# Query softmax attention with its norms in groups of four token tiles on three engines, and half of the first softplus inside the recurrent loop

## The diff under test

`GroupNorm` takes the place of `Norm` in `mamba_out` and `query_softmax_attention`. It works on groups of four tiles: DVE takes the statistics of a group, ACT makes 1/sqrt(v + eps) as exp(-0.5·ln(v + eps)) in two small instructions, DVE makes -mean·rstd, and ACT normalizes the four tiles with one instruction each. The groups are interleaved. In `mamba_out` POOL adds fn_b to x0, and ACT writes the first norm to PSUM; in `query_softmax_attention` POOL makes `base` = x + beta1 before the attention loop, the statistics and the first normalizing read PSUM directly (the copies of line 1881 are gone), the relu is one DVE instruction out of PSUM with its addition (no ACT instruction), and PE turns a group as soon as its affine step is made. In `mamba`, m = 2 and 3 of segment 0 are made at units 8 to 18, as in the others.

```diff
+class GroupNorm:
+    GT = 4
+    N = NT // GT
...
+    def statistics(self, eng, src, q, run):
+        for t in self.tiles(q):
+            eng.bn_stats(self.bn[:, t, :], src(t)).then_inc(self.stats[run], 1)
+        eng.wait_ge(self.stats[run], (2 * q + 1) * self.GT)
+        for t in self.tiles(q):
+            eng.bn_aggr(self.mv[:, t, :], self.bn[:, t, :]).then_inc(self.stats[run], 1)
+    def root(self, eng, q, run):
...
+        eng.wait_ge(self.stats[run], (2 * q + 2) * self.GT)
+        eng.activation(rstd, self.mv[:, q * self.GT:(q + 1) * self.GT, 1], ACT.Ln, bias=self.eps).then_inc(self.rooted[run], 1)
+        eng.wait_ge(self.rooted[run], 2 * q + 1)
+        eng.activation(rstd, rstd, ACT.Exp, scale=-0.5).then_inc(self.rooted[run], 1)
+    def shifts(self, eng, q, run):
+        at = slice(q * self.GT, (q + 1) * self.GT)
+        eng.wait_ge(self.rooted[run], 2 * q + 2)
+        eng.scalar_tensor_tensor(out=self.shift[:, at], in0=self.mv[:, at, 0], scalar=-1.0, in1=self.rstd[:, at],
+                                 op0=ALU.mult, op1=ALU.mult).then_inc(self.shifted[run], 1)
+    def normalize(self, eng, src, dst, q, run):
+        eng.wait_ge(self.shifted[run], q + 1)
+        for t in self.tiles(q):
+            eng.activation(dst(t), src(t), ACT.Identity, bias=self.shift[:, t:t + 1], scale=self.rstd[:, t:t + 1])\
+                .then_inc(self.normed[run], 1)
...
-        for m in range(M):
+        for m in range(M // 2):
             softplus(0, m)
...
-            if g > 0:
-                if p == 8:
-                    remainder(g, 2)
...
+            if p == 8:
+                remainder(g, 2)
...
 def mamba_out(sh):
+    def pool(eng):
...
+        eng.wait_ge(loaded, 48)
+        for q in range(Q):
+            rows = x0[:, q * gn.GT:(q + 1) * gn.GT, :]
+            eng.tensor_tensor(rows, rows, fb.unsqueeze(1).to_broadcast(wide), ALU.add).then_inc(based, 1)
...
     def scalar(eng):
+        for k in range(Q + 3):
+            if k < Q:
+                gn.root(eng, k, run1)
+            if 0 <= k - 1 < Q:
+                gn.normalize(eng, tile, spot, k - 1, run1)
+            if 0 <= k - 2 < Q:
+                gn.root(eng, k - 2, run2)
+            if 0 <= k - 3 < Q:
+                gn.normalize(eng, tile, tile, k - 3, run2)
...
     def vector(eng):
...
+        def affine(q):
+            gn.wait_normed(eng, q, run1)
+            eng.wait_ge(loaded, 48)
+            eng.tensor_tensor(group(q), group(q), fw.unsqueeze(1).to_broadcast(wide), ALU.mult).then_inc(scaled, 1)
+            eng.wait_ge(based, q + 1)
...
+            eng.tensor_tensor(sh.x[:, at, :], group(q), x0[:, at, :], ALU.add).then_inc(added, 1)
...
+            gn.statistics(eng, tile, q, run2)
...
 def query_softmax_attention(sh):
     def vector(eng):
...
+        def add_relu(n):
+            eng.wait_ge(s["affine"], n + 1)
+            for j in (2 * n, 2 * n + 1):
+                eng.wait_ge(s["f_done"], j + 1)
...
+                ins_ = eng.scalar_tensor_tensor(rows_o, ps[:, j, :].rearrange("p (t d) -> p t d", t=2), 0.0, rows_o, ALU.max, ALU.add)
+            did(ins_)
+            gn.statistics(eng, tile, n, runs[1])
...
+        for k in range(Q + 3):
+            if k < Q:
+                add_relu(k)
+            if 0 <= k - 1 < Q:
+                gn.shifts(eng, k - 1, runs[1])
+            if 0 <= k - 2 < Q:
+                second_affine(k - 2)
+            if 0 <= k - 3 < Q:
+                gn.shifts(eng, k - 3, runs[2])
...
     def tensor(eng):
...
-        eng.wait_ge(s["step"], AFFINE0)
-        tn.tensor(eng, lambda t, c: o[:, t, c * P:(c + 1) * P], t2, lambda e, t: None)
+        tn.tensor(eng, lambda t, c: o[:, t, c * P:(c + 1) * P], t2, lambda e, t: e.wait_ge(s["affine"], t // gn.GT + 1))
```

## The computation

```python
def _mamba(x, ...):                       # _L0_attn_ref: 4 blocks, each on a layer norm of x
    u, z = jnp.split(x @ in_w, 2, axis=-1)
    u = silu(conv(u))
    dbl = u @ xw
    dt = jax.nn.softplus(dbl[..., :DT_RANK] @ dtw + dtb)
    y = _selective_scan(u, dt, A, Bm, Cm, Dp)     # h = exp(dt*A)*h + dt*u*B ; y = h.C
    return (y * silu(z)) @ ow
...
def _L0_xattn_ref(Q, K1, K2, ...):
    ...
    out = Q_ + jnp.einsum('bqk,bkd->bqd', A, V_)  # A: softmax over the queries
    out = _layernorm(_merge_heads(out, B), g0, beta0)
    out = out + jax.nn.relu(out @ Wo + bo)
    return _layernorm(out, g1, beta1)
...
x = _layernorm(x + _L0_attn_ref(x, ...))          # _L0_attn_ref ends in _layer_norm(x, fn_w, fn_b)
x = _layernorm(x + _L0_xattn_ref(x, ctx_1024, ctx_1024, ...))
```

## Where the time went without the edit

| | us |
|---|---|
| median of 3 runs | 4878.37 |
| lowest, highest of the 3 | 4876.42, 4889.35 |
| the profiled execution | 4889.27 |
| its span in the profile | 4887.6 |
| PE busy in the span | 4027.9 (82%) |
| DVE busy | 3347.8 (68%) |
| POOL busy | 2261.5 (46%) |
| ACT busy | 1997.2 (41%) |

### One profiled run, no edit

One profiled execution on the slowest core, in us unless ns is written; L12 is line 12 of the kernel. 1 busy time (PEld: TensorE's weight loads), 2 busy tenths in 40 slices (PEclk: granted clock), 3 DMA queues, 4 the chain that ended last, 5 costly groups with the idle time before them and its releaser, 6 DMA issues. The chain is left out here.

```text
span 4887.6 us, 50670 instructions
## 1 busy us (share of the span) xinstructions
PE 4027.9 (82%) x16032; PEld 2220.7 (45%) x16032; DVE 3347.8 (68%) x5467; ACT 1997.2 (41%) x3277; POOL 2261.5 (46%) x1890
## 2 busy tenths in 40 slices
PE   5888888888888888849747887999968999967898
PEld 1233333333333333324422325888833444656898
DVE  4999999999999999984576654444445555054433
ACT  4666666666566666522223442111121444322100
POOL 6888888888888888920020111444330111000320
PEclk8999999999999999989977887999987999988899
DMA  2122221222222222210024311000042221000000
GB/s 79 60 66 79 65 71 62 67 79 71 66 67 76 65 71 67 70 48 3 1 89 48 47 19 44 27 26 27 1 109 83 44 52 24 9 15 0 26 18 31
DMA packets 223222, 240.90 MB, mean 49 GB/s; under 512 B 100481, under 2 KB 131516, under 8 KB 222716
## 3 DMA queue, kind: packets, MB, share of 16 engines
q1 hardware_dynamic: 222972, 237.82, 18.0%
HBM read 209.58 MB, written 25.69 MB: 48 GB/s over the span
## 5 line engine op out<-in xcount | busy, mean ns | idle before, releaser
L473 POOL TENSOR_TENSOR arena<-arena 128x512 f32<-128x512 f32 x1024 | 1279.7, 1271 | 289.3 <-DVE arena L760 282.2
L760 DVE TENSOR_TENSOR_SCAN arena<-psum,arena 128x512 f32<-128x512 f32 x1024 | 1271.4, 1242 | 91.1 <-POOL arena L473 50.7
L865 PE MATMUL psum<-arena,base 128*128 128x512 f32 x2048 | 1108.4, 641 | 270.0 <-DVE arena L735 264.4
L638 ACT ACTIVATE psum<-arena 128x512 f32<-128x512 f32 x1024 | 704.5, 689 | 772.9 <-DVE arena L760 769.6
L865 PEld LDWEIGHTS psum<-arena,base 128*128 128x128 f32 x2048 | 355.6, 196 | 909.2 <-DVE arena L735 752.2
L224 POOL TENSOR_TENSOR rounded<-arena,rounded 128x512 fp32r<-128x512 f32 (+2 forms) x181 | 315.3, 1748 | 803.0 <-DVE rounded L220 803.0
L735 DVE TENSOR_TENSOR arena<-arena,psum 128x512 f32<-128x512 f32 x1024 | 673.6, 658 | 0.0
L230 PE MATMUL psum<-rounded 128*128 128x256 f32 (+1 forms) x1728 | 561.4, 325 | 37.4 <-DVE arena L1650 17.9
L231 PE MATMUL psum<-rounded 128*128 128x256 f32 (+1 forms) x1728 | 560.8, 325 | 2.3 <-issue 2.3
L232 PE MATMUL psum<-rounded 128*128 128x256 f32 (+1 forms) x1728 | 559.9, 324 | 0.0
L1119 DVE TENSOR_REDUCE arena<-psum 128x1 f32<-128x512 f32 (+3 forms) x768 | 402.6, 554 | 194.7 <-PE psum L1182 133.3
(11 more groups left out here) (283 smaller groups left out, 5365.4 us busy)
## 6 DMA issues: line engine op xcount, KB each, us to landing
arena<-mb_b_rows SPq DMA_DIRECT2D x512, 256.0 KB, 3.1
arena<-L_ffn_w SPq DMA_DIRECT2D x34, 512.0 KB, 4.3
arena<-f_parts SPq DMA_DIRECT2D x96, 128.0 KB, 7.0
arena<-l_parts SPq DMA_DIRECT2D x96, 128.0 KB, 6.2
l_v<-arena SPq DMA_DIRECT2D x16, 512.0 KB, 3.5
arena<-l_v SPq DMA_DIRECT2D x32, 256.0 KB, 4.3
f_parts<-arena SPq DMA_DIRECT2D x24, 256.0 KB, 2.4
l_parts<-arena SPq DMA_DIRECT2D x24, 256.0 KB, 2.3
```

The costliest lines, as they stand in the source:

```text
L473: eng.tensor_tensor(drive[:, u % RD, :], dtu[:, g % 2, m, :], b_sb[:, v % RB, :], ALU.mult)\
L638: eng.activation(ps[:, DECAY + u % 2, :], dt[:, g % 2, m, :], ACT.Exp, scale=a_neg[:, g // 4 % 2, m, n:n + 1]).then_inc(decay_ready, 1)
L760: eng.tensor_tensor_scan(h[:, u % RH, :], ps[:, DECAY + u % 2, :], drive[:, u % RD, :], first, ALU.mult, ALU.add).then_inc(scanned, 1)
L865: mm = eng.matmul(ps[:, Y + u % 2, :], sh.ident, hc[:, u % RW, :], start=False, stop=n == NS - 1)
```

## Timing with the edit

Change in run time: -1.0%.

The changed kernel took **4831.7 us** (median of four runs, 4827.24 to 4836.37), the kernel before on the same chip 4877.4 (4872.52 to 4889.35). The ratio is 0.990 with a 95% interval of 0.9881 to 0.9919, so it is 0.8 to 1.2% faster. The prediction was 4836, range 4825 to 4850.

What follows compares the result with a forecast made beforehand. The prediction took all three touched places to be bound by DVE or something DVE waits for. Gains of 14.5, 1.3 and 26.5 us, standing one behind the other, add to 42.3: 4878.4 to 4836 us, range 4825 to 4850.

Steps and rivals of the forecast that it cites:

- A: Start of the recurrent loop: moving two softplus of segment 0 off the path gains 14.5 us, bounds 11 to 17.6.
- B: `mamba_out` in groups: gains 1.3 us, bounds from 4 us gained to 1.5 us lost.
- C: End of query attention in groups: gains 26.5 us, bounds 22 to 29.
- Line 701's share: Loop, unit 7 of segment 0: DVE's small instruction falls from 3.52 to about 0.6 us, 2.9 us less.
- by the row of 3.52 us it waits to the end of the run: `mamba_out`: DVE's two-SBUF-input `shifts` waits until POOL's whole run of additions ends, at 2166.8 us.
- The range of -1.3 to -3.7: `mamba_out`: its sum in us if a POOL instruction blocks DVE only for that one instruction, by the Trainium skill.
- POOL's second additions: The `base` additions beside PE's projections: hold up DVE's key products, costed at nothing, at most 10 us without cover.
- Gain eaten: Loop: a segment 0 unit waiting for something of fixed time takes back the start's 14.5 us; 4850 us, chance 5%.
- Shifts get through: `mamba_out`: DVE's shifts get in after each POOL instruction, gaining 2.4 us more; 4834 us, chance 8%.
- Low clock: End of query attention: PE's 27 us product takes up to 54 in the low clock; 4863 us at full price, 5%.
- Groups don't overlap: Both norm stages: each of 20 groups pays 2.8 us on the path, +36 us net; 4872 us, chance 3%.
- Tables: ACT in the norms: Ln, Exp and Identity each load their table, 60 loads, 77 us; 4913 us, chance 1.5%.

Runs made afterwards that it cites:

- pool16: Changed kernel with POOL's four additions of fn_b over four tiles made as sixteen over one tile, without gaps; line 217 took 0.74 us, `mamba_out` 35.7 us.
- early_rows: Changed kernel with x0, fn_w and fn_b loaded from the loop's last segment on, POOL's additions starting at the loop's end; 4864.3 us in one run, `mamba_out` 31.1 us.
- c_only: Kernel before with only the new end of query attention and POOL's base additions; ratio 0.9986 to the kernel before, that stretch 88.0 us.
- best: Changed kernel with segment 0's softplus at units 12 to 27, earlier loads, and POOL adding fn_b before the loop's end; 4814.1 us, ratio 0.9855 to the kernel before.
- after_again: The changed kernel, unaltered, measured again; 4840.2 us against 4880.6 for the kernel before, ratio 0.9915.
- c_table: c_only plus one ACT table load holding Ln and Exp ahead of the query stage end's first root; ratio 0.9952 to the kernel before, stretch 72.97 us.
- a_only: Kernel before with only the softplus of m = 2 and 3 of segment 0 moved to units 8 to 18; ratio 0.9967 to the kernel before.

## Afterwards

### Why the prediction was right, and where its steps were not

| | forecast | measured |
|---|---|---|
| A | -14.5 | -14.2 |
| B | -1.3 | -2.6 |
| C | -26.5 | -28.1 |
| sum | -42.3 | -44.9 |

The measured parts are from the profiles before and after; A has 1.6 us of a later start taken out of it.

**A.** POOL's first softplus began 1.6 us later in the profile after (53.96 against 52.35). Over the fourteen profiles it began between 52.2 and 54.7 us, early and late in both forms of the start, so this is counted to the spread and not to the change. Without it the first scan is 14.75 earlier, as forecast, and the loop 0.6 longer, which is within its spread. The 26.3 us from the softplus of m = 2 to unit 19's drive came out as 26.3 (79.76 to 106.08), the waits as 2.8 us where about 3 stood, unit 20's scan 39.1 us behind the first where 39.0 stood. Line 701's share, -2.9, came too, though the reason given for it holds only in part: the run of drives is broken, but why a run of drives excludes DVE is not known.

**B.** The step that failed is the one that said "by the row of 3.52 us it waits to the end of the run". One row was made into a rule, while fourteen rows of the same line (0.47 to 0.77 us) spoke against it. The one in segment 1, which the prediction took for the end of a run, is among them: POOL's line 452 follows that pair without a pause. That it did no harm was luck: line 217 met the last addition, where both readings give the same. The size was off by 1.3 us, of which its own terms give 1.1: fn_b landed 9.0 us behind the loop's end, not 9.3; an addition took 2.31 us, not 2.46, four of them on the path; the last eight tiles took ACT 4.0, not 4.2. The four other profiles of this code, at -1.9 to -2.1 us, are nearer to the forecast. The range of -1.3 to -3.7, which the prediction worked out from the Trainium skill's rule, holds all five, but so wide a range decides nothing here; pool16 and early_rows do.

**C.** Product 23.6 us behind the turning (24.2 forecast), 27.0 us long (27.0), and 21.0 us from its end to ACT's last row (22); the 0.6 and the 1.0 are what C gained beyond the forecast. The prediction held 1.5% against table loads because the order of the changed kernel has none, which is sound for that kernel. But it added C as a part by itself, and the price of C hangs on B having removed the Sqrt. That was not seen, the sum was right without it because all parts were in, and the expectation of c_only inherited the gap.

**POOL's second additions** did what was said: DVE's eight key products took 10.84 us instead of 5.77 and nothing waited for them. The +2.9 us of that stretch are 0.8 us that PE's key projections begin later behind the issue of the context load (17.2 against 16.4), and 2.0 from there to DVE's first maximum, where the granted clock was 0.61 for some microseconds (2241 to 2245; before, at the same instructions, 1.00). That is no more than its spread: in the twelve profiles other than before and best, with and without the additions, the stretch took 206.9 to 211.2 us, in after_again 208.8, in c_table 211.1, in c_only 207.7.

**The rivals.** *Gain eaten*: no, a_only. *Shifts get through*: they do between POOL's additions (pool16, early_rows), and it was given 8%; its gain of 2.4 us did not come, because line 217 met the last one. *Low clock*: it exists, at 23 us, in one profile of ten. *Groups don't overlap*: no; without the stagger the stage's end would lose 15.8 us rather than 34. *Tables*: 24 loads and 15 us as soon as C stands without B.

**The sum.** The measured -45.7 us has an interval of -58 to -39.5. The parts give -44.9, or -40.3 as they stand in the two profiles, with the later start and the 2.9 us in them; the whole time can't tell these apart. The profiles' own difference, -54.5, has 12.9 us from self-attention. There the granted clock differed for 160 us on end, first before, then after:

```profile
2737.70:2897.70 160.00, 136.09 (x871) 51.58 (x871) 99.53 (x230) 74.48 (x100) 23.30 (x58) 0.87 0.28 38
```

```profile
2697.40:2857.40 160.00, 132.10 (x933) 48.73 (x925) 108.61 (x245) 81.53 (x110) 24.62 (x61) 0.99 0.27 38
```

Over fourteen profiles that phase took 466 to 489 us, in kernels with and without the change at either end. That is the spread of the runs, and the prediction was right not to carry the profiled execution's 10.9 us above the median into its sum. Whether the change moves the odds of the lower level there is open.

### What to carry to other kernels

Before adding up the parts of a change, ask what state each leaves behind on each engine: the table on ACT was worth 15 of C's 28 us, and one load placed by hand makes it independent of what ran before (c_table). When one row contradicts a rule and many rows don't, price both, and look at whether the place in question tells them apart at all. Stagger groups where one engine's latency (here 2.7 us a group) would lie on the path, and count only the groups that no other engine covers; and issue loads by when their memory is free, not by when their stage begins. With POOL's additions moved up behind them that was worth 17 us in best (6.6 and 10.8).

### What the runs showed of the hardware that was not expected

- Ln and Exp next to each other cost two table loads of 1.28 us each, or none, depending on which table an earlier and unrelated instruction left: 24 against 0 in the same code.
- A DVE instruction with two SBUF inputs gets in at the next boundary between two additions of POOL (0.74, 1.31, 0.66 us long, each to within 0.05 us of an addition's end), and POOL's row of additions is no longer for it (9.24 and 9.26 us). Yet in a run of sixteen drives it was kept out over two boundaries, four times out of four, and a pause of 0.17 us between drives let it in; and beside a TENSOR_SCALAR of 1.93 us on POOL it was through in 0.42 us.
- With the same instructions ahead of it, PE's product ran at a granted clock of 1.00 in nine profiles and at 0.50 over its whole 49 us in one.
- Self-attention, the same code in all fourteen kernels, ran between 466 and 489 us. In the two profiles compared, the granted clock of 160 us in it was 0.87 and 0.99.
